# A pair's TensorE period in four stretches of one tiling

### What does this kernel compute?

```python
def attention(queries, keys, values):            # B = 8, S = 256, D = 128; H = 16 heads of 64
    q = (queries @ wq_w + wq_b) ...              # (B, H, S, 64)
    k = concatenate([keys @ wk_w + wk_b, mk])    # S + 128 memory keys = 384
    v = concatenate([values @ wv_w + wv_b, mv])
    attn = softmax(q @ k.T / sqrt(64))
    return (attn @ v) @ wo_w + wo_b

x = x + tanh(g_xattn) * attention(layernorm(x), ctx, ctx)
x = x + tanh(g_ffn) * ffn(layernorm(x))          # 8 routed experts of width 176, top 2, and a shared one of 352
```

### Which lines change?

The tables of task times give another order: S0 S1 M0 M1, A0 A1 A2 P, M2 M3 S2, V N Q K. The product M1 takes its maxima's scores from double bank 0 in place of 1, so that M0 to M3 are on double banks 2, 0, 2, 1. The tables of the other engines follow the new order; reciprocals (`R`), normalising (`C`, `B`, `H`) and the LayerNorm and routing tasks on VectorE move by 0.05 to 0.55 of a period. One exception of the start (`Q` of the second pair) is dropped. The diff, cut to the lines of one period:

```diff
 PE_TURN = {...
-           "Q": [(1, -1.28)], "K": [(1, -1.08)], "V": [(1, -1.34)],
-           "M": [(1, -0.82), (1, -0.65), (1, -0.54), (1, -0.52)], "N": [(1, -0.3)],
-           "S": [(1, 0.0), (1, 0.09), (1, 0.37)], "A": [(1, 1.2), (1, 1.52), (1, 1.6)],
-           "P": [(2, 2.29)], ...
+           "Q": [(1, -1.26)], "K": [(1, -1.08)], "V": [(1, -1.32)],
+           "M": [(1, -0.82), (1, -0.8), (1, -0.45), (1, -0.43)], "N": [(1, -0.27)],
+           "S": [(1, 0.0), (1, 0.09), (1, 0.59)], "A": [(1, 1.22), (1, 1.3), (1, 1.38)],
+           "P": [(2, 2.47)], ...
 ACT_TURN = {...
-            "Q": [(1, -1.2)], ..., "N": [(1, -0.25)], "E": [(1, 0.09), (1, 0.19), (1, 0.46)], "T": [(1, 1.69)],
-            "H": [(4, 6.35), (4, 6.42), (4, 7.32), (4, 7.4)], ...
+            "Q": [(1, -1.18)], ..., "N": [(1, -0.22)], "E": [(1, 0.09), (1, 0.19), (1, 0.68)], "T": [(1, 1.48)],
+            "H": [(4, 6.6), (4, 6.95), (4, 7.6), (4, 7.95)], ...
 DVE_TURN = {...
-            ... "V": [(1, -1.27)],
-            "M": [(1, -0.8), (1, -0.62), (1, -0.52), (1, -0.42)],
-            "R": [(4, 4.7), (4, 4.8), (4, 4.95), (4, 5.0), (4, 5.13), (4, 5.31), (4, 5.7), (4, 5.82)], ...
+            ... "V": [(1, -1.24)],
+            "M": [(1, -0.8), (1, -0.7), (1, -0.44), (1, -0.34)],
+            "R": [(4, 4.93), (4, 4.98), (4, 5.03), (4, 5.15), (4, 5.4), (4, 5.45), (4, 5.5), (4, 5.93)], ...
 POOL_TURN = {...
-             "W": [(1, -1.45)], "D": [(1, 0.38), (1, 0.66)], "C": [(4, 6.22), (4, 6.3), (4, 7.05), (4, 7.15)],
-             "B": [(4, 6.92), (4, 7.0), (4, 7.95), (4, 8.05)], ...
+             "W": [(1, -1.45)], "D": [(1, 0.57), (1, 0.8)], "C": [(4, 6.36), (4, 6.46), (4, 7.3), (4, 7.43)],
+             "B": [(4, 7.06), (4, 7.19), (4, 8.06), (4, 8.19)], ...
 FIRST_PE = {...
-            ("V", 0): -0.6, ("Q", 1): -0.32}
+            ("V", 0): -0.6}
...
-        S_DOUBLE, M_DOUBLE = (0, 1, 0), (2, 1, 2, 1)
+        S_DOUBLE, M_DOUBLE = (0, 1, 0), (2, 0, 2, 1)
```

More of the change, by code:

```diff
@@ L69 @@
             "w": [(8 * NBLK, -3.975), (8 * NBLK, -3.97)], "b": [(8 * NBLK, -1.95)], "x": [(8, -2.06)],
-            "Q": [(1, -1.2)], "K": [(1, -1.0)], "N": [(1, -0.25)], "E": [(1, 0.09), (1, 0.19), (1, 0.46)], "T": [(1, 1.69)],
-            "H": [(4, 6.35), (4, 6.42), (4, 7.32), (4, 7.4)], "Y": [(8, 8.93)], "L": [(8, 17.93)], "X": [(8, 19.1)]}
+            "Q": [(1, -1.18)], "K": [(1, -1.0)], "N": [(1, -0.22)], "E": [(1, 0.09), (1, 0.19), (1, 0.68)], "T": [(1, 1.48)],
+            "H": [(4, 6.6), (4, 6.95), (4, 7.6), (4, 7.95)], "Y": [(8, 8.93)], "L": [(8, 17.93)], "X": [(8, 19.1)]}
 DVE_TURN = {"s": [(8, -3.5)], "c": [(8, -3.98)], "w": [(8 * NBLK, -3.94), (8 * NBLK, -3.93)],
-            "u": [(8 * NBLK, -3.9)], "x": [(8, -1.98)], "Q": [(1, -1.14)], "K": [(1, -0.93)], "V": [(1, -1.27)],
[4 rows of a table removed]
+            "u": [(8 * NBLK, -3.9)], "x": [(8, -1.98)], "Q": [(1, -1.14)], "K": [(1, -0.93)], "V": [(1, -1.24)],
[4 rows of a table added]
 POOL_TURN = {"r": [(8, -3.0)], "n": [(8, -2.9)], "u": [(8 * NBLK, -1.9), (8 * NBLK, -1.85), (8 * NBLK, -0.85)],
-             "W": [(1, -1.45)], "D": [(1, 0.38), (1, 0.66)], "C": [(4, 6.22), (4, 6.3), (4, 7.05), (4, 7.15)],
-             "B": [(4, 6.92), (4, 7.0), (4, 7.95), (4, 8.05)], "R": [(8, 16.1)], "U": [(8, 16.2), (8, 16.2), (8, 16.2), (8, 16.2)]}
+             "W": [(1, -1.45)], "D": [(1, 0.57), (1, 0.8)], "C": [(4, 6.36), (4, 6.46), (4, 7.3), (4, 7.43)],
+             "B": [(4, 7.06), (4, 7.19), (4, 8.06), (4, 8.19)], "R": [(8, 16.1)], "U": [(8, 16.2), (8, 16.2), (8, 16.2), (8, 16.2)]}
 UNITS = {"w": 2, "b": 1, "t": 1, "u": 4, "c": NBLK, "x": NBLK, "s": NBLK, "n": NBLK, "r": NBLK, "Q": PAIRS, "K": PAIRS, "V": PAIRS, "M": CH * PAIRS,
```

### What did one profiled run look like?

One profiled execution on the slowest core, in us unless ns is written; L12 is line 12 of the kernel. 1 busy time (PEld: TensorE's weight loads), 2 busy tenths in 40 slices (PEclk: granted clock), 3 DMA queues, 4 the chain that ended last, 5 costly groups with the idle time before them and its releaser, 6 DMA issues.

```text
span 536.5 us, 9348 instructions
## 1 busy us (share of the span) xinstructions
PE 501.4 (93%) x3487; PEld 344.9 (64%) x3487; DVE 352.8 (66%) x618; ACT 290.0 (54%) x417; POOL 342.5 (64%) x275
## 2 busy tenths in 40 slices
PE   1789999999999999999999999898999889999996
PEld 0566756666667667665766766564567667777774
DVE  3765677567667667668756756675567867577653
ACT  3455654646554664655465566346657444565443
POOL 4445474973897696596679759536095675745553
PEclk9999999999999999999999999899999899999999
DMA  7500003201400600410050055008023000000000
GB/s 284 152 1 1 2 1 43 37 1 20 60 2 2 79 1 0 56 25 2 3 79 1 0 68 148 2 5 162 36 40 40 1 21 1 1 20 1 20 2 20
DMA packets 18508, 19.31 MB, mean 36 GB/s; under 512 B 2088, under 2 KB 13472, under 8 KB 18464
## 3 DMA queue, kind: packets, MB, share of 16 engines
q1 hardware_dynamic: 17264, 16.60, 17.3%
q10 hardware_dynamic: 1200, 2.12, 1.1%
HBM read 9.27 MB, written 1.05 MB: 19 GB/s over the span
## 4 chain that ended last, share of the span: by engine, by line
PE 80%; DVE 9%; ACT 3%; issue 3%; DMA 2%; POOL 1%; SPq 0%; POOLq 0%; DVEq 0%; ACTq 0%
PE bank_o L568 11%; PE double L640 11%; PE double L477 8%; PE double L545 7%; PE double L505 6%; PE bank_o L661 6%; PE bank_o L561 5%; PE double L490 5%; PE double L531 5%; PE double L535 4%; PE bank_s L589 3%; PE bank_o L602 3%; DVE nmax L976 2%; PE double L650 2%; PE double L516 1%
## 5 line engine op out<-in xcount | busy, mean ns | idle before, releaser
L976 DVE TENSOR_REDUCE nmax<-double 128x2 fp32r<-128x768 f32 x128 | 119.5, 955 | 48.3 <-PE double L505 48.3
L799 ACT ACTIVATE probs<-double 128x1024 f32<-128x1024 f32 x96 | 95.8, 1023 | 54.7 <-PE double L545 40.5
L1233 POOL TENSOR_TENSOR psum_keys<-probs 128x1024 f32<-128x1024 f32 x30 | 71.5, 2383 | 59.3 <-ACT probs L799 36.7
L1282 POOL TENSOR_TENSOR qk<-ffn_work,qk 128x512 fp32r<-128x512 f32 x55 | 71.2, 1295 | 50.5 <-ACT qk L864 50.3
L1237 POOL TENSOR_TENSOR psum_keys<-psum_keys,probs 128x1024 f32<-128x1024 f32 x30 | 71.6, 2387 | 1.2 <-ACT probs L799 1.2
L1243 POOL TENSOR_TENSOR o_raw<-o_raw,r_bc 128x512 f32<-128x512 f32 x32 | 40.8, 1284 | 44.3 <-DMA r_bc<-recip 44.2
L1097 DVE TENSOR_TENSOR ffn_work<-double,ffn_work 128x512 f32<-128x512 f32 x56 | 38.3, 686 | 40.0 <-PE double L640 30.3
L856 ACT ACTIVATE ffn_work<-double 128x512 f32<-128x512 f32 x56 | 33.5, 599 | 55.7 <-PE double L640 55.6
L568 PE MATMUL bank_o<-probs,v_sb 128*64 128x256 f32 x512 | 62.3, 385 | 0.0
L545 PEld LDWEIGHTS double<-qk 64*128 64x128 f32 x768 | 55.5, 187 | 4.1
L545 PE MATMUL double<-qk 64*128 64x256 f32 x768 | 56.8, 280 | 0.0
(11 more groups left out here) (170 smaller groups left out, 876.9 us busy)
## 6 DMA issues: line engine op xcount, KB each, us to landing
r_bc<-recip SPq DMA_DIRECT2D x64, 128.0 KB, 3.7
x_tok<-in_x SPq DMA_DIRECT2D x4, 256.0 KB, 6.7
ffn_work<-in_ctx SPq DMA_DIRECT2D x4, 256.0 KB, 9.1
out<-ffn_work SPq DMA_DIRECT2D x3, 256.0 KB, 2.3
ffn_work<-in_L_ffn_w_gate SPq DMA_DIRECT2D x1, 704.0 KB, 5.5
ffn_work<-in_L_ffn_w_up SPq DMA_DIRECT2D x1, 704.0 KB, 6.4
bv_room<-in_L_ffn_w_down SPq DMA_DIRECT2D x1, 704.0 KB, 5.4
psum_keys<-in_selector SPq DMA_DIRECT2D x1, 704.0 KB, 6.3
```

Of the source, the lines that this page charges most:

```text
L799: nc.scalar.activation(probs[:, gp % PSLOT, j, :, :], double_of("S", n)[:, :, :], ACT.Exp).then_inc(att["exped"], 1)
L976: nc.vector.tensor_reduce(nmax[:, gp % 2, c:c + DK + 1:DK], double_of("M", n)[:, :, 0:T], axis=AX.X, op=ALU.max, negate=True).then_inc(att ...
L1233: nc.gpsimd.tensor_tensor(total, at[:, 0], at[:, 1], ALU.add).then_inc(att["summed1"], 1)
L1282: nc.gpsimd.tensor_tensor(hid_parts[:, n % 3, 1, :], hid[:, n % 3, :], hid_parts[:, n % 3, 0, :].bitcast(F32), ALU.subtract).then_inc(ffn[ ...
```

### How fast was the old version?

| | |
|---|---|
| median of three runs | 539.89 us (536.3 to 540.47) |
| profiled execution, its time | 538.76 us |
| profiled execution, its span | 536.5 us |
| TensorE matmuls (PE) | 501.4 us busy, 93% |
| VectorE (DVE) | 352.8 us, 66% |
| ScalarE (ACT) | 290.0 us, 54% |
| GpSimd (POOL) | 342.5 us, 64% |
| granted TensorE clock | 0.992 |

### What was predicted before the run?

The prediction took TensorE to bound the attention stage, a pair being its matmul pieces plus waits ending there. Savings of 10 us less 4 us of new waits left 6 us: 534 us, 8 times in 10 within 526 to 542 us.

### What happened to the run time?

The kernel now needs 1.6% less time.

The changed kernel takes 531.81 us (median of four runs, 529.92 to 532.35); beside it the kernel before took 540.18 us. The ratio is 0.984, with a 95% interval of 0.9816 to 0.9864: 8.4 us or 1.6% faster. The profiled execution took 532.18 us; its span is 530.0 us against 536.5 us, so 6.5 us of the gain can be read from the two traces.

The account below looks back on a forecast made before the run.

Parts of the forecast that it names:

- Three value products in a row cost 2.75 us in place of 2.89 us: On TensorE in each pair: one change of tiling fewer among the value products, 0.14 us less.
- The wait of the fourth score product on the second's maxima goes, 0.18 us a pair: On TensorE: with the maxima on three double banks, the last two score products need 0.36 us, not 0.54 us.
- Up to 0.1 us for the second product's wait on the first exponential: New TensorE wait: the second product takes the first exponential's bank, freed just as it is due; up to 0.1 us.
- A tie, 0 to 0.2 us a pair, ahead of the transposes of the maxima: Before the transposes: about 1.8 us of scores and projection against two reductions of 1.82 us; 0 to 0.2 us lost.
- Together 0.32 us for each of 32 pairs, 10 us, of which 6 us would remain: Tiling and wait savings on TensorE over all pairs, 10 us, less 4 us for new waits, leaving 6 us.
- The way to the other side: VectorE late to third and fourth maxima in most pairs, some 0.5 us each: 16 us lost, 546 us; slower 0.14.

### Why the kernel became faster, and what of the prediction held

The prediction was 534 us within 526 to 542 us; 531.81 us was measured, 8.4 us under the 540.18 us beside it. The direction and about the size came out, but the path by which the 6 us were forecast is not the one by which the 8.4 us came. That 534 us lay so near is luck: the gain that was summed over all pairs is not there, and the one that came was not in the sum.

**The main cause.** The routing steps of VectorE no longer hold TensorE. This expert routing for token blocks 0 and 1 falls into pairs 19, 20, 27 and 28 of the 32. In the kernel before its steps stood ahead of the keys' low part and between two maxima, both of which TensorE needs, and one tiny operation on 128x4 or 128x32 could last 1.3 to 1.4 us beside an operation of GpSimd: TensorE waited 1.03, 1.01 and 1.96 us. With the new order the maxima come in two twos, with 2 us of idle VectorE between them, and the longest routing steps were moved there; the waits that are left are 0.20 and 0.36 us.

With twelve of the sixteen routing operations of those two blocks left out, the old order took 534.57 us (0.9898 of before) and the new one 533.00 us (0.9873): the routing was worth 5.7 us to the old order and nothing measurable to the new.

In the traces the four periods account for 5.58 of the 6.5 us of span between the two profiled runs, and without the routing operations the two orders take the same time in them (46.87 and 46.75 us). About 1.4 us of the 5.58 is a stretch at half clock in the profiled run of the kernel before (pair 28 took 16.98 us there and 15.61 us in a run with the same routing and no such stretch), so some 4.2 us are left, of which the waits explain 3.4 us. The granted clock there (us from the start; columns: stretch, length, PE, weight load, VectorE, ScalarE, GpSimd, granted clock, DMA share, GB/s):

```profile
340.00:342.00 2.00, 2.00 (x12) 0.65 (x6) 0.51 (x4) 0.00 (x0) 0.42 (x1) 0.53 0.00 0
342.00:344.00 2.00, 2.00 (x22) 1.65 (x18) 1.03 (x2) 0.26 (x1) 2.00 (x2) 0.62 0.00 0
```

That this stretch belongs to the order is proved by no run. The other 1.9 us of the 8.4 us lie between the profiled runs and the medians, and no trace shows where.

**The order brings two thirds alone, the places nothing alone.** The new order with the side work of VectorE, ScalarE and GpSimd at its old places took 0.9894 of before, the moved side work in the old order 1.0135, both together 0.984. The routing steps moved alone in the old order made it 1.0114: they then stood between the second, third and fourth maxima, which there follow each other closely, and the transposes of the maxima waited 3.00 us.

**Three value products in a row cost 2.75 us in place of 2.89 us.** Held: 2.74 us, so a change of tiling between score and value products costs 0.14 to 0.15 us here. But the gain was lost again, as told below. The Trainium skill, "TensorEngine Tiling (Array Packing)", section "Key Properties", says that changing the tiling mode drains the engine; by that rule, the trace agrees, with these 0.15 us for the change saved.

**The wait of the fourth score product on the second's maxima goes, 0.18 us a pair.** The wait went (the last two products took 0.55 us, the first of them behind a change of tiling), but its gain did not arrive: the four products took 1.16 us after and 1.10 us before. The first two took 0.61 us where 0.36 us was expected, since M1's bank now comes free with the first exponential.

**Up to 0.1 us for the second product's wait on the first exponential.** This is the term of the sum that was mis-sized: the weight load of that product waits 0.26 us for it, in a plain pair. I had let the product start when the exponential ends, without the time from its end to the start of the weight load, and half of a merged group's 1.97 us leaves no margin of a tenth.

**A tie, 0 to 0.2 us a pair, ahead of the transposes of the maxima.** Held: they took 0.34 us in place of 0.24 us.

**Together 0.32 us for each of 32 pairs, 10 us, of which 6 us would remain.** This step failed. The 0.15 us gained and the 0.06 + 0.10 us lost cancel: a plain pair takes 10.04 us before and 10.05 us after, and pairs 1 to 19 together 196.32 and 196.28 us. An average over all pairs was forecast where the gain was in a few.

**The way to the other side: in the new order VectorE comes late to the maxima, and the kernel gets slower.** VectorE being late was seen as a danger for the new order only. It was the state of the old one, in the pairs with routing: the rows read ahead were of pairs without it, and the stalls of pairs 20 and 28 (1.01 and 1.96 us) stood in the same trace. The new order with all side work at its old places gained 5.8 us, part of it in pairs 15 and 23 (9.62 us instead of 10.05), where the LayerNorm statistics stood between two maxima. General slack of VectorE is not what the order brought: with a reduction of 0.54 us added in every pair the old order took 1.0027 of before, and the new one 0.9913 against 0.984 without it; a plain pair kept its 10.04 and 10.05 us in both.

**Left open.** From pair 29 to the FFN the kernel gained 1.65 us. There ScalarE waits, ahead of an exponential, for GpSimd's normalised outputs: 2.12 and 1.42 us before, 1.19 us after. Their tasks were moved. With the order alone the stretch took 33.61 us, as before (33.38 us), and with both 31.73 us; but the run with the order alone had 4 us at a granted clock of 0.51 and 0.63 there and the two others none. By these clocks some 1.7 us of its 33.61 us is the clock (an estimate), so the order may bring this gain too. It was not isolated. The new places of the side work other than routing seem to cost about 1.4 us in pairs 1 to 19 (194.91 us with the order alone, 196.28 us with both); which of its tasks does so was not tried.

### What carries over to other kernels?

When a schedule repeats with side work in some periods only, compare the length of every period before summing a typical one: the gain may be in the four periods that differ. A reordering that leaves the sum of the bottleneck's own work as it is can still pay by gathering another engine's urgent work into bursts, with one gap long enough for that engine's longest side task; the task must then be placed in that gap, and the same place in the old order may be the worst one.

### What did the runs show of the hardware?

A tiny VectorE operation can last as long as GpSimd's. The cast of 128x8 elements took 0.16 us while GpSimd was idle (at 247.37 us in the changed kernel, where GpSimd did nothing from 247.23 to 249.68 us) and 1.67 us when started under an addition of GpSimd that ended at 243.71 us; a sum of 128x4 took 1.32 us and ended with GpSimd's operation too. The reductions and the operations that read PSUM kept their times (0.95 us, 0.75 us) beside it. The Trainium skill, "SBUF — State Buffer", section "Who interferes with whom", says that a VectorE cast or a VectorE operation with two SBUF inputs can contend with GpSimd, that whoever issues first has the ports for the whole instruction and the other blocks fully, and that a reduction never does; by that rule, the trace agrees in all three.

A stall of TensorE was followed in some runs by a stretch at the lower clock. With the routing steps moved alone, the granted clock around the wait of 3.00 us (columns: stretch, length, PE busy, weight load, VectorE, ScalarE, GpSimd, granted clock, DMA share, GB/s):

```profile
252.00:254.00 2.00, 1.23 (x10) 0.77 (x6) 1.97 (x5) 0.60 (x1) 1.64 (x1) 1.00 0.00 0
254.00:256.00 2.00, 0.00 (x0) 0.00 (x0) 1.93 (x12) 0.00 (x0) 0.28 (x2) 1.00 0.01 4
256.00:258.00 2.00, 1.56 (x9) 1.27 (x10) 1.85 (x4) 0.82 (x2) 0.99 (x1) 0.85 0.00 0
258.00:260.00 2.00, 2.00 (x6) 1.61 (x5) 1.22 (x2) 0.47 (x1) 0.00 (x0) 0.50 0.00 0
```

A granted clock of 0.50 is 1.2 GHz, the lower of TensorE's two levels. The twelve matmuls of the output projection in this stretch took 4.24 us, and 2.80 us in other pairs, so this wait cost another 1.4 us. It did not always follow: the old order with the added reduction had the same wait in pair 28 (1.98 us, a period of 15.61 us) and no such stretch there. Inside the attention each of the five traces of the old order has such a stretch, and so have the two of the new order with the routing steps at their old places; the traces of the changed kernel, of it with the added reduction and of it without the routing operations have none. So the clock may be a part of the gain in the medians too; no run isolates it. I had counted waits at their own length only.
